# Making a batch's last four attention outputs inside the next batch, with a second bank for the head's sums

**Trace summary.** One profiled execution on the slowest core, in us unless ns is written; L12 is line 12 of the kernel. 1 busy time (PEld: TensorE's weight loads), 2 busy tenths in 40 slices (PEclk: granted clock), 3 DMA queues, 4 the chain that ended last, 5 costly groups with the idle time before them and its releaser, 6 DMA issues.

```text
span 5532.2 us, 587349 instructions
## 1 busy us (share of the span) xinstructions
PE 4381.6 (79%) x263627; PEld 3694.4 (67%) x263627; DVE 5131.8 (93%) x31055; ACT 2532.2 (46%) x12555; POOL 5.7 (0%) x16
## 2 busy tenths in 40 slices
PE   7887777777777777777777777777777777777777
PEld 3446666666666666666666666666666666666666
DVE  5569999999999999999999999999999999999999
ACT  3334444444444444444444444444444444444444
POOL 0000000000000000000000000000000000000000
PEclk9999999999999999999999999999999999999999
DMA  5100000000000000000000000000000000000000
GB/s 226 48 16 0 0 8 0 8 0 0 8 0 8 0 8 0 8 0 0 8 0 8 0 8 0 0 8 0 8 0 8 0 0 8 0 8 0 8 0 8
DMA packets 11597, 57.06 MB, mean 10 GB/s; under 512 B 2616, under 2 KB 2616, under 8 KB 8512
## 3 DMA queue, kind: packets, MB, share of 16 engines
q1 hardware_dynamic: 11056, 55.84, 2.6%
q10 hardware_dynamic: 528, 1.05, 0.1%
HBM read 40.11 MB, written 16.78 MB: 10 GB/s over the span
## 4 chain that ended last, share of the span: by engine, by line
PE 60%; DVE 24%; issue 14%; ACT 1%; DMA 1%; DVEq 0%; SPq 0%; ACTq 0%
PE ps L647 55%; DVE xb L688 9%; DVE tanh_parts L688 6%; DVE drive L688 3%; DVE xb L848 3%; DVE xb L964 2%; PE ps L536 2%; ACT xb L445 1%; DVE xb L868 1%; PE ps L591 1%; PE ps L554 1%; PE ps L580 1%; PE ps L570 1%; DMA xb<-in_x 0%; DVEq L1087 0%
## 5 line engine op out<-in xcount | busy, mean ns | idle before, releaser
L647 PE MATMUL ps<-coup,tanh_parts 128*16 128x96 f16 (+1 forms) x262272 | 4033.2, 220 | 1074.5 <-DVE tanh_parts L688 1067.2
L647 PEld LDWEIGHTS ps<-coup,tanh_parts 128*16 128x16 f16 x262272 | 3533.4, 89 | 1574.9 <-DVE tanh_parts L688 1493.8
L688 DVE SCALAR_TENSOR_TENSOR xb<-xb 128x64 f32<-128x64 f32 (+2 forms) x17412 | 2942.6, 210 | 17.7
L445 ACT ACTIVATE xb<-xb 128x24 f32<-128x24 f32 (+1 forms) x4098 | 941.4, 230 | 2307.1 <-DVE xb L688 2296.4
L848 DVE STREAM_TRANSPOSE xb<-ps 128x96 f32<-128x96 f32 (+1 forms) x4096 | 1288.8, 315 | 75.2 <-PE ps L647 1.1
L688 DVE SCALAR_TENSOR_TENSOR tanh_parts<-xb,tanh_parts 128x24 f16<-128x24 f32 (+1 forms) x4098 | 702.0, 171 | 123.4 <-ACT xb L445 85.2
L467 ACT ACTIVATE tanh_parts<-xb 128x24 f16<-128x24 f32 (+1 forms) x4096 | 714.2, 221 | 94.6
L504 ACT ACTIVATE xb<-xb 128x64 f32<-128x64 f32 x2048 | 499.9, 244 | 64.0
L868 DVE SCALAR_TENSOR_TENSOR xb<-xb 128x64 f32<-128x64 f32 x2049 | 448.4, 219 | 6.9
L458 ACT ACTIVATE xb<-xb 128x64 f32<-128x64 f32 x1024 | 263.6, 257 | 263.1 <-DVE xb L688 263.1
L975 DVE TENSOR_SCALAR xb<-xb 128x64 f32<-128x64 f32 x512 | 157.9, 308 | 0.0
(11 more groups left out here) (71 smaller groups left out, 604.0 us busy)
## 6 DMA issues: line engine op xcount, KB each, us to landing
xb<-in_x SPq DMA_DIRECT2D x8, 2048.0 KB, 8.0
drive<-in_x_pt SPq DMA_DIRECT2D x8, 2048.0 KB, 24.4
out_pt<-drive SPq DMA_DIRECT2D x16, 1024.0 KB, 4.7
drive<-in_coupling_t SPq DMA_DIRECT2D x8, 512.0 KB, 11.4
mask_v<-in_cond SPq DMA_DIRECT2D x8, 132.0 KB
probs<-in_wo ACTq DMA_DIRECT2D x1, 1024.0 KB, 5.5
w_qkv<-in_wq SPq DMA_DIRECT2D x1, 64.0 KB, 3.7
w_qkv<-in_wk SPq DMA_DIRECT2D x1, 64.0 KB, 5.2
```

The costliest lines, as they stand in the source:

```text
L445: nc.scalar.activation(cols(tanh_sb, CHUNKS[j]), cols(q, CHUNKS[j]), ACT.Tanh, scale=unit_of[1.0])\
L647: last = nc.tensor.matmul(product(s, j)[SQ * g:SQ * g + ROWS, :], tanh_parts[:, s % 2, k, :], coup[:, k, part, g, n0:n1, :].rearrange("p c ...
L688: return V.scalar_tensor_tensor(out=out, in0=a, scalar=factor, in1=c, op0=ALU.mult, op1=op1)
```

**Timings so far.**

- median of 3 executions: 5534.93 us (5532.83 to 5535.47)
- the profiled execution, its span: 5533.98 us, 5532.2 us
- TensorE, VectorE, ScalarE busy: 4381.6, 5131.8, 2532.2 us
- row maximum (L703): 64 x 1223 ns
- add of an output (L688 into drive, two forms): 64 x 1348 ns
- copy of a transposed half by VectorE (L713): 64 x 685 ns
- start of scores of two successive batches: 137.01 and 185.01 us
- first groups of the integration's matmuls: from about 430 us on

**Task.**

```python
xt = jnp.transpose(x, (0, 2, 1))
q, k, v = xt @ Wq[1], xt @ Wk[1], xt @ Wv[1]              # (8, 1024, 32)
scores = jnp.einsum('bqd,bkd->bqk', q, k) * sqrt_dk_inv
scores = scores * hmask + (1.0 - hmask) * -1e+30
attn = jax.nn.softmax(scores, axis=2) * vmask
out = jnp.tile(attn @ v, (1, 1, 16)) @ Wo
x = x + jnp.transpose(out, (0, 2, 1))
...
(_, _), q_trace = jax.lax.scan(scan_fn, (cond, cond), drive_of_x)   # 4-stage steps: tanh(q) @ coupling.T and more
return x + q_trace
```

**Change tried.** Outputs 4 to 7 of a batch, on TensorE and VectorE alike, move from the batch's end into tiles 1 to 4 of the next batch, one behind each transposition; those of the last batch stay behind it. The second head's sums go to bank 2, half of the second scores buffer, so that head no longer waits for adds, and the next batch's second scores wait for the copy of that head. The sum over `Wo` keeps bank 6.

```diff
--- before.py
+++ after.py
@@ -207,9 +207,10 @@
         ps = ctx.enter_context(nc.psum_tensor("ps", [P, NBANK, BANK], F32))
         score_ps = [ps[:, 0:2, :].rearrange("p a n -> p (a n)"), ps[:, 2:4, :].rearrange("p a n -> p (a n)")]
         turn_ps = [ps[:, 4, :], ps[:, 5, :]]
-        head_ps = ps[:, 6, :]
+        head_ps = [ps[:, 6, :], ps[:, 2, :]]
 
         out_ps = [ps[:, 7, :], ps[:, 6, :]]
+        wo_ps = ps[:, 6, :]
 
         qkv_ps = score_ps[0]
         small_ps = ps[:, 7, :]
@@ -401,7 +402,7 @@
                 act.wait_ge(head_done, b * HALVES + (half + 1))
 
                 wait_if_any(act, out_done, b * NC + TILES * half)
-                nc.scalar.activation(head_t[:, :], head_ps, ACT.Copy).then_inc(head_ready, 1)
+                nc.scalar.activation(head_t[:, :], head_ps[half], ACT.Copy).then_inc(head_ready, 1)
 
             def attend(b, more):
                 for t in range(NC):
@@ -523,13 +524,14 @@
             pe.wait_ge(wo_loaded, 16)
             wo_rows = probs[:, :, :].rearrange("p a (c n) -> p (a c) n", n=T)
             for c in range(KT):
-                last = nc.tensor.matmul(head_ps, stack_sum[:, :, :].rearrange("p g d -> p (g d)"), wo_rows[:, c, :],
+                last = nc.tensor.matmul(wo_ps, stack_sum[:, :, :].rearrange("p g d -> p (g d)"), wo_rows[:, c, :],
                                         start=(c == 0), stop=(c == KT - 1))
             last.then_inc(wo_summed, 1)
             def scores(b, t):
 
                 if t == 1:
                     wait_if_any(pe, probs_ready, b * NC)
+                    wait_if_any(pe, head_ready, b * HALVES)
                 if t >= 2:
                     pe.wait_ge(probs_ready, b * NC + (t - 1))
                 for h in range(HALVES):
@@ -562,20 +564,19 @@
 
                 if half == 0:
                     wait_if_any(pe, out_added, b * NC)
-                else:
-                    pe.wait_ge(out_added, b * NC + TILES)
 
                 for k in range(NC):
                     g = k % STRIPS
-                    last = nc.tensor.matmul(head_ps[DK * g:DK * (g + 1), :], v_sb[:, k, :], probs_t[:, k, :],
+                    last = nc.tensor.matmul(head_ps[half][DK * g:DK * (g + 1), :], v_sb[:, k, :], probs_t[:, k, :],
                                             start=(k < STRIPS), stop=(k >= NC - STRIPS),
                                             tile_position=(0, DK * g), skip_group_check=True)
                 last.then_inc(head_done, 1)
 
-            def output(b, t):
-                pe.wait_ge(head_ready, b * HALVES + (t // TILES + 1))
-                if t % TILES >= 2:
-                    pe.wait_ge(out_added, b * NC + (t - 1))
+            def output(done, t):
+
+                pe.wait_ge(head_ready, done * HALVES + (t // TILES + 1))
+                if t >= 2:
+                    pe.wait_ge(out_added, done * NC + (t - 1))
                 q0 = P * (t % TILES)
                 nc.tensor.matmul(out_ps[t % 2], head_t[:, q0:q0 + P], wo_sum[:, :], start=True, stop=True)\
                   .then_inc(out_done, 1)
@@ -611,6 +612,8 @@
                     if t == TILES + 1:
                         head(b, 0)
                     turn(b, t - 1)
+                    if t <= TILES and not (isinstance(b, int) and b == 0):
+                        output(b - 1, TILES + t - 1)
                     if t > TILES + 1:
                         output(b, t - TILES - 2)
                 if more:
@@ -619,8 +622,6 @@
                 for t in range(2, TILES):
                     output(b, t)
                 head(b, 1)
-                for t in range(TILES, NC):
-                    output(b, t)
 
             pe.wait_ge(consts_loaded, 16 * 5)
             project(0)
@@ -636,6 +637,8 @@
             with pe.Fori(1, B - 1) as b:
                 attend(b, True)
             attend(B - 1, False)
+            for t in range(TILES, NC):
+                output(B - 1, t)
 
 
             def products(s, kj, j, begins, ends):
@@ -695,7 +698,7 @@
             dve.wait_ge(wo_summed, 1)
 
             dve.wait_ge(pool_ready, MATRICES + 1)
-            V.tensor_copy(wo_sum[:, :], head_ps).then_inc(wo_ready, 1)
+            V.tensor_copy(wo_sum[:, :], wo_ps).then_inc(wo_ready, 1)
 
 
             def row_max(b, t):
@@ -723,10 +726,11 @@
                                 inv_sum[:, r].rearrange("p (c o) -> p c o", o=1),
                                 cond_sb[:, r, bass.ds(b, 1)], ALU.mult).then_inc(row_scale_ready, 1)
 
-            def add_output(b, t):
-                dve.wait_ge(out_done, b * NC + (t + 1))
-                dve.wait_ge(row_scale_ready, b * HALVES + (t // TILES + 1))
-                column = steps[:, :, bass.ds(b + B * t, 1)].rearrange("p t o -> p (t o)")
+            def add_output(done, t):
+
+                dve.wait_ge(out_done, done * NC + (t + 1))
+                dve.wait_ge(row_scale_ready, done * HALVES + (t // TILES + 1))
+                column = steps[:, :, bass.ds(done + B * t, 1)].rearrange("p t o -> p (t o)")
                 axpy(column, out_ps[t % 2], row_scale[:, t:t + 1], column).then_inc(out_added, 1)
 
             dve.wait_ge(consts_loaded, 16 * 5)
@@ -751,6 +755,8 @@
                     row_max(b, t)
                     if t >= 1:
                         copy_turned_low(b, t - 1)
+                    if 1 <= t <= TILES and not (isinstance(b, int) and b == 0):
+                        add_output(b - 1, TILES + t - 1)
                     if t == TILES + 1:
                         scale_rows(b, 0)
                     if t > TILES + 1:
@@ -763,8 +769,6 @@
                 for t in range(2, TILES):
                     add_output(b, t)
                 scale_rows(b, 1)
-                for t in range(TILES, NC):
-                    add_output(b, t)
 
 
             for c in range(NC):
@@ -802,6 +806,8 @@
             with dve.Fori(1, B - 1) as b:
                 attend(b, True)
             attend(B - 1, False)
+            for t in range(TILES, NC):
+                add_output(B - 1, t)
```

**After the run.** Faster: a run takes 0.95% less time than it did.

The changed kernel takes 5481.83 us (5480.86 to 5482.48, four executions) against 5533.88 us of the kernel before in the same comparison: 52.05 us less, a ratio of 0.9905 with an interval of 0.9889 to 0.9920.

The account below looks back on a forecast made before the run. Attention was taken as bounded by one chain through TensorE and VectorE. Saving 9.7 - 3.4 = 6.3 us at seven boundaries (44 us), plus some 2 us in the last batch, about 46 us, gave 5489 us, range 5480 to 5501.

Parts of the forecast that it names:

- The boundary: Between two batches: the second head starts once its operands are copied and the next scores follow, 9.7 us saved.
- The clock at the head: A batch's last head: 3.31 us behind a gap at clock 0.64, about 1.9 expected; staying low gives back 10 us.
- The price of the outputs: In the next batch's tiles: each moved output pushes the next scores by 0.86 us, 3.4 us for four.
- That TensorE would pace these tiles: Tiles with moved outputs: VectorE's work, about 3.3 us per tile, stays just under TensorE's pace.
- the forecast's 44 us at the boundaries: Seven batch boundaries: net 9.7 - 3.4 = 6.3 us saved at each, 44 us.
- The last batch: End of attention: the head starts earlier there too, some 2 us more saved.
- The integration: The time loop behind attention, some 5,100 us in 512 steps, which a longer program might disturb.
- The strongest way to the other side: Time loop: a longer program adds 0.12 us a step, 61 in all, ending near 5550 us; chance of slower 0.02.

**Why the prediction was right, and which term was off.**

**The main cause.** Two waits left the chain at the end of each batch. The second head (the product with V for a batch's last 512 queries) no longer stands behind the adds of outputs 2 and 3, and the next batch's scores no longer stand behind four outputs paced by their adds. In the traces the stretch from a batch's projection to the next batch's first scores fell from 21.54 to 11.74 us, and four outputs reappeared in the next batch's tiles at 2.5 to 2.7 us. Each part was shown alone: giving the second head a bank of its own, with the outputs left in place, saved 29.6 us; moving the outputs, with the old bank, saved 22.0, together 51.6. The whole change saved 52.05 us (5533.88 to 5481.83).

**The boundary: right.** The forecast had the head start when its operands are copied and the next scores follow at once, 9.7 us earlier than before. Measured were 9.80 us at the boundary that the forecast was read from. Over all seven it is 8.2 to 11.5 us, 68.6 together and again 9.8 in the mean. That the mean came out so is partly luck: at the first boundary of the kernel before, the head had kept the full clock (1.92 us), so there was less to gain, and at the last the clock still read 0.50 over the first outputs behind the head, so there was more. The head starts right behind VectorE's copy, and its move to half of a scores buffer costs nothing, as its copy (0.6 us) ends 1.8 us before the scores that wait for it.

**The clock at the head: right, and now shown.** The forecast took the head's 3.31 us for a consequence of the gap ahead of it and expected 1.9 without. In the kernel before, TensorE waited 2.94 us there and the granted clock read 0.50, the lower of its two levels, in the first 2 us of such a head; in the changed kernel the wait is 0.27 us, the clock 1.00 and the head 1.92 us. A window and a head of the kernel before:

```profile
127.90:129.90 2.00, 2.00 (x12) 0.61 (x16) 0.17 (x1) 0.00 (x0) 0.00 (x0) 0.50 0.97 397
...
367.42 3.64 PE L570 MATMUL ps<-probs_t,v_sb 128*32 128x512 f32 x16 [2.94 <-DVE drive L688]
```

The rival cause, the load of the next x at the same time, fell twice. With the old bank kept and the gap filled with three products that nothing reads, all second heads took 1.92 us with the load still running, and the kernel was 7.1 us faster than without the filling. And in the kernel before, the head at 367.42, where no further x is left to load, took 3.64 us at a clock of 0.50 with a DMA share of 0.00. The page "TensorE: Matmul & The Clock Gate" of the Trainium skill, in its part on the HAM clock gate, gives TensorE two clocks, 1.2 GHz after idleness and 2.4 GHz when busy; the 0.50 and the 1.00 of this trace agree.

**The price of the outputs: mis-sized.** This is the step that was off, and most of why 52 us were saved where 46 were forecast. The forecast priced an output by what it adds to tiles that TensorE fills, 0.86 us, 3.4 us for four. That price came from tiles 6 and 7, where there was no waiting to fill. Tiles 1 to 4 had some. These are scores of the kernel before in those tiles; the batch's first head follows at 153.78:

```profile
145.98 1.88 PE L536 MATMUL ps<-k_aug,q_aug 128*128 128x512 f32 x4
...
148.81 1.88 PE L536 MATMUL ps<-k_aug,q_aug 128*128 128x512 f32 x4
...
151.40 1.88 PE L536 MATMUL ps<-k_aug,q_aug 128*128 128x512 f32 x4
```

The head came 2.38 us behind the last scores ahead of it, held by ScalarE's copy, and one pair of scores came 2.83 us behind the one before it, held by an exponential; with the outputs in between the head comes after 1.83 us (139.10 to 140.93), and 2.59 us is what two scores are apart where nothing waits. The outputs went into these 0.55 and 0.24 us. Measured, four outputs cost 2.68 us by the traces before and after, and 2.51 us by the trace of the changed kernel with them alone left out (5462.18 us). That TensorE would pace these tiles, as forecast, held: with an output two scores are 3.45 us apart (132.20 to 135.65), and VectorE still stood idle 0.2 us ahead of its maximum in tiles of that length. Over seven boundaries the forecast's price was too high by 7 x (3.44 - 2.68) = 5.3 us, so the forecast's 44 us at the boundaries become 49, and with 2 us of the last batch 51, which is what the traces show for attention (51.4).

**The last batch: right.** Some 2 us were forecast. From its outputs 2 and 3 to the integration's first matmul it took 424.25 - 406.46 = 17.79 us before and 372.81 - 356.96 = 15.85 after, 1.94 less: before, the head waited 1.89 us there for an add, and after, it does not wait.

**The integration: not disturbed.** The strongest way to the other side was a longer program that slows the 512 steps. Their first matmuls, before and after:

```profile
424.25 5.53 PE L647 MATMUL ps<-coup,tanh_parts 128*16 128x96 f16 x256 [6.39 <-ACT tanh_parts L479]
...
372.81 5.38 PE L650 MATMUL ps<-coup,tanh_parts 128*16 128x96 f16 x256 [6.39 <-ACT tanh_parts L480]
```

From there to the end of the span it was 5107.95 us before and 5106.29 after, 1.7 less, and between 5104.8 and 5107.2 in the four kernels of the experiments; of the 53.1 us between the two profiled spans 51.4 lie in attention. The 1.7 us are within what those kernels differ by, and their cause stays open.

**What to carry to other kernels.**

Look for work at the end of a loop's turn whose result nobody in the next turn needs, and for the buffer that ties a consumer to it: here a shared bank and the place in TensorE's order each held the chain, and each was worth its own share. Price moved work in the stretch where it lands, not where the same work runs now: waits that are there already take part of it. A wait just ahead of a TensorE stretch costs more than itself where the clock falls in it, so compare the durations of the same matmuls at two places before you put a price on the wait.

**What was not expected of the hardware.**

A gap of the same length did not always cost the clock. With the old bank and the outputs moved, two heads each waited 2.94 us under the same load of x, and one took 1.93 us at a clock of 1.00 and the other 3.52 us at 0.54; in the kernel before, the first batch's head took 1.92 us behind 2.83 us and later ones 3.2 to 3.6 us behind 2.94 us, while with the move alone the first head took 3.17 us behind the same 2.83. The page "TensorE: Matmul & The Clock Gate" of the Trainium skill, in its part on the HAM clock gate, says that the number of slow matmuls at a kernel's start varies between runs of one kernel; here the loss also varies between batches of one execution. And adding 2.7 us of useless products ahead of the head made that kernel faster, 5508.24 to 5501.18 us, and its times steadier, a spread of 0.7 us instead of 9.3.
